# Chunk loops of two prototype layers and two expert stages written out as straight code

## What was changed

In the two prototype layers and in the chunk loop of the two expert stages, the hardware loop becomes a Python loop, on PE, ScalarE and VectorE. The chunk's number is then a constant: each chunk has its own instructions, addresses are fixed, and every wait is for a constant count. `Steps`, VectorE's own counter, needs no register (`steps.enter` and `steps.leave`) there any more. The order of the instructions on each engine, the buffers and the arithmetic are the same. The loops of other stages, and the logit loops at the head of the expert stages, stay.

```diff
@@ PE, proto_layer
-                with pe.Fori(0, NC - 1) as c:
+                for c in range(NC - 1):
                     chunk(c, True)
                 chunk(NC - 1, False)
                 front_left(s)
@@ ScalarE, proto_layer
-                with act.Fori(0, NC - 1) as c:
+                for c in range(NC - 1):
                     chunk(c, True)
                 chunk(NC - 1, False)
@@ ScalarE, experts
-                with act.Fori(0, NC) as c:
+                for c in range(NC):
                     for e in range(E):
                         u = c * E
                         act.wait_ge(hid_psum, u + (NC * E * n + e + 1))
@@ VectorE, proto_layer
-                with dve.Fori(0, NC - 1) as c:
-                    steps.enter(c, 18)
+                for c in range(NC - 1):
                     chunk(c, True)
-                steps.leave(NC - 1)
                 chunk(NC - 1, False)
@@ VectorE, experts
-                with dve.Fori(0, NC - 1) as c:
-                    steps.enter(c, 3)
+                for c in range(NC - 1):
                     chunk(c, True)
-                steps.leave(NC - 1)
                 chunk(NC - 1, False)
```

## The computation

```python
x = x + attn_a(ln(x))                    # L0
x = x + proto(ln(x))                     # prototype layer 1   <- touched
x = x + attn_b(ln(x))
x = x + proto(ln(x))                     # prototype layer 2   <- touched
x = x + linear_attn(ln(x))               # L1
x = x + experts(ln(x))                   # expert stage 1      <- touched
x = x + rotary_attn(ln(x))
x = x + experts(ln(x))                   # expert stage 2      <- touched

def proto(xf):                           # 32 prototypes, rank 16
    dists = sqrt(max(d2(xf, prototypes), 0)); w = softmax(-dists / t)
    topw, topi = top_k(w, 2); topw = topw / sum(topw)
    return sum(topw[:, k] * (A[topi_k] @ (B[topi_k] @ xf) + bias[topi_k]) for k in (0, 1))

def experts(xt):                         # 8 experts, hidden size 256
    probs = softmax(xt @ Wg)
    gate = ...                           # one expert per token, chosen with a capacity
    return sum(gate[:, e] * (gelu(xt @ W1[e]) @ W2[e]) for e in range(8))
```

## The kernel as it stood

| what | value |
|---|---|
| time, median of 3 runs | 2127.66 us (2124.85 to 2128.41) |
| the profiled execution's own time | 2131.87 us |
| its span in the profile | 2129.9 us |
| PE busy | 1749.3 us (82%) |
| ScalarE busy | 1373.9 us (65%) |
| VectorE busy | 1301.2 us (61%) |
| mean granted clock of PE | 0.92 of full speed |
| instruction fetches by DMA (queues q8 and q14) | 1.76 MB |

### Its profile

One profiled execution on the slowest core, in us unless ns is written; L12 is line 12 of the kernel. 1 busy time (PEld: TensorE's weight loads), 2 busy tenths in 40 slices (PEclk: granted clock), 3 DMA queues, 4 the chain that ended last, 5 costly groups with the idle time before them and its releaser, 6 DMA issues. The chain is left out here.

```text
span 2129.9 us, 32708 instructions
## 1 busy us (share of the span) xinstructions
PE 1749.3 (82%) x12810; PEld 742.1 (35%) x12810; DVE 1301.2 (61%) x2304; ACT 1373.9 (65%) x1842; POOL 67.5 (3%) x146
## 2 busy tenths in 40 slices
PE   5858588888888885695597769999999999997388
PEld 4536321111111254564365512222222222222356
DVE  5585700000000174575887888999899999972687
ACT  1113499999999842313374817777777777776266
POOL 2000000000000000010001500000000000000000
PEclk9979889999999987797698979999999999999589
DMA  1000000000000000001000000000000000000000
GB/s 52 1 15 0 0 1 1 1 1 1 1 1 1 1 5 1 1 2 40 1 0 6 2 0 1 1 1 1 1 1 1 1 1 1 1 1 13 28 1 20
DMA packets 10527, 11.13 MB, mean 5 GB/s; under 512 B 1985, under 2 KB 8481, under 8 KB 10401
## 3 DMA queue, kind: packets, MB, share of 16 engines
q1 hardware_dynamic: 10400, 9.36, 1.5%
HBM read 8.25 MB, written 1.05 MB: 4 GB/s over the span
## 5 line engine op out<-in xcount | busy, mean ns | idle before, releaser
L1399 ACT ACTIVATE probs<-banks 128x512 f32<-128x512 f32 x1024 | 529.6, 603 | 186.4 <-PE banks L1140 185.1
L2046 DVE TENSOR_REDUCE W4K<-banks 128x2 f32<-128x1024 f32 x472 | 556.2, 1221 | 65.0 <-PE banks L1150 65.0
L1283 ACT ACTIVATE BIG<-banks 128x1536 f32<-128x1536 f32 x342 | 459.2, 1584 | 1.4 <-PE banks L704 1.2
L1140 PE MATMUL banks<-BIG 128*128 128x512 f16 x1024 | 308.7, 385 | 3.9 <-DVE W4K L2068 2.8
L716 PE MATMUL banks<-BIG 128*32 128x512 f32 x2048 | 274.5, 608 | 6.0 <-DVE W4K L1713 5.6
L1162 PE MATMUL banks<-probs,W4K 128*32 128x512 f32 x2048 | 273.6, 606 | 0.8 <-ACT probs L1399 0.6
L704 PE MATMUL banks<-BIG 32*128 32x512 f16 x1024 | 134.3, 386 | 61.7 <-ACT BIG L1283 61.7
L1140 PEld LDWEIGHTS banks<-BIG 128*128 128x128 f16 x1024 | 81.4, 97 | 290.2 <-ACT probs L1399 248.5
L1713 DVE COPY W4K<-banks 128x512 f32<-128x512 f32 x16 | 11.1, 692 | 268.0 <-PE banks L716 268.0
L1150 PE MATMUL banks<-BIG 64*128 64x512 f16 x944 | 146.8, 385 | 0.6
L1352 ACT ACTIVATE W4K<-banks 128x1024 f32<-128x1024 f32 x64 | 65.4, 1022 | 100.2 <-PE banks L1016 93.3
(11 more groups left out here) (338 smaller groups left out, 1997.9 us busy)
## 6 DMA issues: line engine op xcount, KB each, us to landing
BIG<-in_m_w SPq DMA_DIRECT2D x2, 1024.0 KB, 5.4
BIG<-W4K SPq DMA_DIRECT2D x64, 1.0 KB
out<-X SPq DMA_DIRECT2D x1, 1024.0 KB, 5.1
a_proj<-in_a_proj SPq DMA_DIRECT2D x16, 1.0 KB
BIG<-in_f_B SPq DMA_DIRECT2D x1, 256.0 KB, 2.8
BIG<-in_f_A SPq DMA_DIRECT2D x1, 256.0 KB, 3.0
a_proj<-in_r_wr SPq DMA_DIRECT2D x1, 256.0 KB, 2.7
W4K<-in_r_br SPq DMA_DIRECT2D x1, 256.0 KB, 3.1
```

Of the source, the lines that this page charges most:

```text
L1140: pe.matmul(ps[score_bank(m)], RK[:, head, kt * P:(kt + 1) * P], RQ[:, head, i % NC * CT:(i % NC + 1) * CT], start=True, stop=True).then_i ...
L1283: act.activation(cprobs[:, m % CRING:m % CRING + w, :], banks[:, m % (2 * CW):m % (2 * CW) + w, :], ACT.Exp, scale=1.0 / (S_COS * S_COS * ...
L1399: act.activation(probs[:, kt % 2, j, :], ps[score_bank(m)], ACT.Exp, scale=1.0 / (S_ROT * S_ROT * (DH + RD) ** 0.5)).then_inc(rexp_done, 1)
L2046: dve.tensor_reduce(mxp[:, b % 2, col0:col0 + TPC * NC + 1:TPC * NC], banks[:, bank:bank + 2, :], AX, ALU.max).then_inc(ring_taken, 1)
```

## Forecast, written ahead of the run

With PE setting the pace inside a chunk, gains could come only where one chunk follows another: 2.2 (first expert stage) + 1.2 (second) + 0.3 (prototype layers) = 3.7 us, 0.17%, giving 2124.0 us, range 2119.0 to 2128.5.

## Measured

About level: a run takes 0.26% less time than it did.

The changed kernel takes 2124.62 us (median of 17 runs, 2121.49 to 2127.03) against 2129.34 us for the kernel before in the same sessions (17 runs, 2124.85 to 2134.6). The ratio is 0.9974, with a 95% interval of 0.9966 to 0.9982: 0.26% faster, about 5.5 us (the two medians by themselves lie 4.7 us apart). The profiled execution itself took 2124.25 us.

A forecast was written before the change was run, and what follows sets the result against it.

The forecast's parts named there:

- Inside a chunk nothing is gained: Expert stages, inside a chunk: PE sets the pace, 2.64 us per expert, and the loop's form adds nothing.
- ScalarE's table reload at the loop's head: First expert stage's boundaries: reload takes 1.28 us, VectorE idles 0.81 us for ScalarE, of which 0.4 counted as gain.
- VectorE's jump: First expert stage: sized by the prototype layer's 0.57 us; with the reload, about 0.9 us at two boundaries, 0.4 at third.
- In the second stage at most 0.7 us is to be had at a boundary: Second expert stage: at most 0.7 us at two boundaries, 0.2 at the third; up to 1.6 us, 1.2 taken.
- In the prototype layers the jump is hidden: Prototype layers: VectorE's 0.57 us jump precedes a 1.27 us wait for PE anyway; 0.3 us gain for both layers.
- Slower, if fresh instructions come late: Each chunk's fresh instructions reach PE late: about 2133 us; chance of slower 0.10, shared with the lower-clock case.
- Slower, if a prototype layer meets the lower clock: Shifted starts give a prototype layer a lower-clock stretch, PE losing a few us: about 2133 us; shared slower chance 0.10.

## Looking back

### Why the prediction was right, and which terms were too small

The measured gain, 0.26% or about 5.5 us, was made where one chunk follows another in the two expert stages: a table reload of ScalarE, and VectorE's jump and register work, no longer stand between PE's products there. Side by side these stages got 3.41 and 2.32 us shorter, 5.73 us in all, at the full granted clock in both kernels, and profiles of further executions of both gave the same to 0.02 us. The forecast had been a gain of 3.7 us, 2.2 and 1.2 of them in the expert stages. The place and the mechanism were right, and the sum was a third too small, so that the gain came to lie just over 0.2% and not just under it. That the forecast time, 2124.0 us, came within 0.6 us of the measured one is luck in part: too small a gain was taken off 2127.66 us, the median of three runs, and the median of 17 is 2129.34 us.

- *Inside a chunk nothing is gained, since PE sets the pace there.* Right. From one expert to the next PE took 2.64 us with the loop and without it. With ScalarE and VectorE written out in the expert stages and PE's loop kept, 5.27 us of the 5.73 were there already.
- *ScalarE's table reload at the loop's head costs about 0.4 us of each boundary.* Right, 0.43 us. The reload takes 1.28 us, and before the change VectorE idled 0.81 us for ScalarE behind it; without the reload VectorE reaches its next sum earlier than PE's last product of the chunk, and waits there for 0.20 us. With the first chunk of ScalarE's expert loop written ahead of the loop no load is left inside it; the jump and the register counts stay, and the expert stages got 2.52 us shorter. So the reload is ScalarE's cost as far as it shows: VectorE's expert loop alone written out brought 2.93 us, and both engines together 5.27, no more than the sum of 2.52 and 2.93. ScalarE's loop wholly written out by itself was not tried.
- *VectorE's jump, sized by the prototype layer's 0.57 us and counted as 0.5, costs something at two boundaries of a stage only.* Too small, by about 0.6 us in the first stage. I took the jump for all of VectorE's loop. The trace shows 0.45 us for it in the expert stages, then 0.21 us ahead of the next low half, where the wait's count is worked out from the loop's register, and in the first stage about 0.1 us ahead of the chunk's statistics (0.15 us before, 0.03 us after). With VectorE's expert loop alone written out the first stage's boundaries got 0.7, 0.7 and 0.2 us shorter; I had counted 0.5, 0.5 and nothing. Another 0.1 and 0.2 us, gained on the way into a stage's first chunk, I had not counted; they came only where PE's loop was written out too.
- *In the second stage at most 0.7 us is to be had at a boundary, because PE then runs at its pace.* The bound was too low. It took 9.9 us between two products and set against them 9.2 us, which is four steps at PE's pace less a product (the forecast's word was three experts, its number that of four steps). But the row of the chain on which it rests starts 0.17 us behind the product itself. By PE's timeline the two products start at 2073.53 and 2084.95 us, 11.42 us apart, where four steps are 10.54 us: 0.88 us. The change gained 0.89, 0.89 and 0.34 us at the three boundaries, and chunk to chunk now takes 21.08 us at all three, eight steps at PE's pace. I had also taken only 1.2 us of the 1.6 us that I thought were there, without a reason from the rows; the stage gave 2.32 us.
- *In the prototype layers the jump is hidden, and 0.3 us is left for both.* Right that it is hidden. VectorE's 0.57 us at the end of a chunk turned into a longer wait for PE's next products, 1.82 us for 1.27. The two layers together changed by 0.16 us when they alone were written out, and the first of them was 0.16 us shorter also in a run that kept its loops, so no gain is shown there.
- *Slower, if fresh instructions come late.* It did not happen. The instruction fetches grew by 0.19 MB, and the expert stages kept their pace to 0.01 us.
- *Slower, if a prototype layer meets the lower clock.* It happened in one profile, by 3.0 us, in the first prototype layer, and not in the next profile of the same kernel. It also happened by 2.9 us where only ScalarE's expert loop had been changed, which runs over 800 us later, so it does not belong to the change.

How large a part the half-clock stretches have in the measured 5.5 us stays open within their size. With only the prototype layers written out the kernel measured 0.15% faster (0.07% to 0.24%), though those layers gained 0.16 us; 3.1 us of its profile lie in the rotary layer, and its mean granted clock was 0.922 to 0.925 in every run, against 0.916 to 0.922 for the kernel before. Whether a shift in the start times makes half-clock stretches rarer there was not tried. With the whole change the mean clock was 0.918 to 0.921, no higher than that, and the 5.7 us of the expert stages are enough to explain the measurement, whose interval is 3.8 to 7.2 us (0.18% to 0.34% of 2129.34).

The Trainium skill (ScalarE: Activation LUTs, What ACT_TABLE_LOAD costs) gives 1283 ns for a load and 1380 ns for a drain, 2.66 us for every switch to a different set of functions. The trace agrees with the load, 1.28 us, and shows no such drain here, where ScalarE had run only the Gelu and the copy since the load before: from the end of ScalarE's copy at 1085.48 us to the start of the Gelu at 1086.79 us are 1.31 us. The Trainium skill (ScalarE activation tables: per-element evaluation and per-set limits, Table sets in the compiler and the runtime) states that loads are placed block by block; the trace agrees, one load at the head of the loop in every pass, and none in it once a chunk with the same table runs ahead of it.

### What to carry to other kernels

In this kernel a loop over few, long bodies cost nothing inside the body, where another engine sets the pace, but at its edge several small costs added up on one chain: a table reload, the jump, and counts worked out from the register. Look at one boundary in the timeline, add up the gaps in which an engine waits for no other, and see which engine's gap the next wait will swallow. To bound what can be gained, take starts and idle times from the engine's timeline; a row of the chain starts where the piece ahead of it ends. Where a table reload at a loop's head costs time, writing the first pass ahead of the loop can remove it and leave the loop, as here for 2.5 us of the 5.7.

### What was not expected of the hardware

- One execution of the same program can differ from the next by 3 us in a stretch of 65 us of a kernel on one core, by where the 1.2 GHz stretches of PE fall: 67.92 and 64.67 us for the first prototype layer, with the rank products at 5.39 and 3.68 us. A single pair of profiles would have put that on the change.
- Between the chunk's store and VectorE's next instruction 0.45 us pass at the loop's edge, and another 0.21 us ahead of the first wait whose count comes from the register. The Trainium skill (Advanced Engine Details and Errata, Control Flow Timing) gives about 108 ns for a compare-and-branch; by that figure the branch would be, as an estimate, a quarter of the 0.45 us. No row here shows the branch's whole cost by itself.
